# Gathering every third group of edge rows a second time in the aggregation of a graph-attention kernel

## The diff under test

The groups 6, 9, 12, ... 78 (25 of 81) are no longer written to `edge_rows` in the score stage. Their source indices are copied to a buffer of their own, `second_idx`, in the stage between. In the aggregation GpSimd gathers their rows from `xl_rows` again with four indirect DMAs each, straight into the slot, where SyncE loaded them before. GpSimd's additions of pieces are placed between these gathers. The waits on stores and loads are recounted. The core of the diff:

```diff
+def gathered_twice(g):
+
+    return g >= AGG_SLOTS and g % 3 == 0
+
+
+def kept_groups(g):
+
+    return len([i for i in range(g % SLOTS, g, SLOTS) if not gathered_twice(i)])
...
+    k.second_idx = ctx.enter_context(nc.sbuf_tensor("second_idx", [P, NG // 3 - 2, GP], I32))
...
-                    if g < NG:
+                    if g < NG and not gathered_twice(g):
                         keep(g)
...
-                    sp.wait_ge(s_kept[i], 16 * len(range(i, NG, GS)))
+                    sp.wait_ge(s_kept[i], 16 * kept_groups(i + GS * len(range(i, NG, GS))))
...
-                        pool.wait_ge(s_kept[g % GS], 16 * (g // GS))
+                        pool.wait_ge(s_kept[g % GS], 16 * kept_groups(g))
...
+                q.mark(nc.gpsimd.tensor_copy(k.second_idx[:, :, :], k.src_idx[:, 2 * AGG_SLOTS * GP // 2:NPAIR].rearrange("p (r w) -> p r w", w=3 * GP)[:, :, 0:GP]))
...
                 def load_edges(g):
-                    sp.wait_ge(s_agg, g - GS + 1)
-                    edge_load(sp, k, g)
+                    if not gathered_twice(g):
+                        sp.wait_ge(s_agg, g - GS + 1)
+                        edge_load(sp, k, g)
...
-                for p, (c, half) in enumerate(PIECES):
+                def add_piece(p):
+                    c, half = PIECES[p]
                     pool.wait_ge(s_piece, p + 1)
...
+                def gather_again(g):
+                    pool.wait_ge(s_agg, g - GS + 1)
+                    for q in range(GP):
+                        nc.gpsimd.indirect_dma_start(
+                            out=gath[:, g % GS, q, :], out_offset=None, in_=k.xl_rows,
+                            in_offset=bass.IndirectOffsetOnAxis(ap=k.second_idx[:, g // 3 - 2, q:q + 1], axis=0)
+                        ).then_inc(s_again[g // 3 % 2], 16)
+
+                for g in range(GS, NG + GS):
+                    if g < NG and gathered_twice(g):
+                        gather_again(g)
+                    for p in range(len(PIECES)):
+                        if ENDS_AT[p] + 1 == g - GS:
+                            add_piece(p)
...
-                    act.wait_ge(s_load[g % GS], 16 * (g // GS + 1))
+                    if gathered_twice(g):
+                        act.wait_ge(s_again[g // 3 % 2], 16 * GP * (g // GS))
+                    else:
+                        act.wait_ge(s_load[g % GS], 16 * (g // GS + 1))
```

More of the change, by code:

```diff
@@ L1600, in aggregate @@
         s_load = k.s_load
+        s_again = [sem(f"s_again{i}") for i in range(2)]
         s_weigh = sem("s_weigh")
@@ L1787, in weigh @@
                 def weigh(g):
-                    v.wait_ge(s_load[g % GS], 16 * (g // GS + 1))
+                    if gathered_twice(g):
+                        v.wait_ge(s_again[g // 3 % 2], 16 * GP * (g // GS))
+                    else:
+                        v.wait_ge(s_load[g % GS], 16 * (g // GS + 1))
                     rows = gath[:, g % GS, 0:DQ, 0:HID].rearrange("p q (h d) -> p q h d", h=HEADS)
```

## The program it belongs to

```python
xl = (x @ Wl).reshape(n, H, D)
xr = (x @ Wr).reshape(n, H, D)
msg = xl[src] + xr[dst]
act = jnp.where(msg > 0, msg, NEG_SLOPE * msg)
e = jnp.einsum('ehd,hd->eh', act, att)
m = jax.ops.segment_max(e, dst, num_segments=n)
p = jnp.exp(e - m[dst])
denom = jax.ops.segment_sum(p, dst, num_segments=n)
alpha = p / (denom[dst] + 1e-16)
out = jax.ops.segment_sum(alpha[..., None] * xl[src], dst, num_segments=n)
```

## Baseline

| | |
|---|---|
| Time, median of 3 (lowest to highest) | 1077.78 us (1077.64 to 1078.13) |
| Profiled execution: its time, its span | 1079.29 us, 1076.8 us |
| TensorE busy | 986.7 us, 92% |
| VectorE busy | 841.2 us, 78% |
| ScalarE busy | 651.6 us, 61% |
| GpSimd busy | 397.1 us, 37% |
| DMA traffic | 221.88 MB, mean 206 GB/s |
| Indirect gathers | x324, 343.0 us on GpSimd |
| DMA queues, share of 16 engines | q1 (hardware) 44.6%, q0 (software) 23.2% |

### Its profile

The page is one execution under the profiler, slowest core; times in us unless marked ns, Lnnn a source line. Parts: engine busy times, 40 slices in busy tenths (PEclk is TensorE's granted clock), DMA queues, the critical chain, the costliest instruction groups (busy, mean ns, idle before and its releaser), DMA issues. The chain is left out here.

```text
span 1076.8 us, 16771 instructions
## 1 busy us (share of the span) xinstructions
PE 986.7 (92%) x5105; PEld 806.0 (75%) x5105; DVE 841.2 (78%) x1399; ACT 651.6 (61%) x1435; POOL 397.1 (37%) x403
## 2 busy tenths in 40 slices
PE   2699879999999999999996799999999979999996
PEld 2586769999999999999994378888888434455443
DVE  5865567888888888888888787888875758887777
ACT  3264446666757667576664668898998235554542
POOL 0211677777777777777741100000000100000000
PEclk9789889999999999999998789999999989999999
DMA  9354588889888899898853679899986332343214
GB/s 241 59 189 113 164 250 254 271 263 289 255 275 277 276 287 294 274 286 270 286 158 121 217 221 318 260 269 282 304 270 205 112 98 68 105 99 104 66 20 76
DMA packets 109989, 221.88 MB, mean 206 GB/s; under 512 B 25825, under 2 KB 58170, under 8 KB 109794
## 3 DMA queue, kind: packets, MB, share of 16 engines
q1 hardware_dynamic: 89053, 158.63, 44.6%
q0 software_dynamic: 20496, 56.86, 23.2%
q10 hardware_dynamic: 356, 5.32, 1.5%
HBM read 157.79 MB, written 73.53 MB: 215 GB/s over the span
## 5 line engine op out<-in xcount | busy, mean ns | idle before, releaser
L997 POOL DMA_INDIRECT score_gath<-xl_rows,misc x324 | 343.0, 1058 | 102.5 <-issue 96.3
L1037 PE MATMUL score_ps_m<-x_hi,score_w_hi 128*128 128x416 f32 (+1 forms) x576 | 209.8, 364 | 1.3 <-DVE score_w_lo L1190 1.2
L1038 PE MATMUL score_ps_m<-x_lo,score_w_hi 128*128 128x416 f32 (+1 forms) x576 | 204.8, 356 | 0.0
L1039 PE MATMUL score_ps_m<-x_hi,score_w_lo 128*128 128x416 f32 (+1 forms) x576 | 204.6, 355 | 0.0
L1689 PE MATMUL ps_all<-agg_gath,agg_hot 128*125 128x256 f32 x648 | 182.8, 423 | 0.1
L1741 ACT ACTIVATE agg_gath<-agg_gath,prob 128x64 f32<-128x64 f32 x648 | 158.8, 337 | 9.6 <-DMA agg_gath<-edge_rows 9.3
L1169 DVE TENSOR_TENSOR score_zb<-score_gath,score_ps_x 128x1024 f32<-128x1024 f32 x81 | 98.8, 1219 | 72.5 <-PE score_ps_x L1020 63.0
L1691 PE MATMUL ps_all<-ext,agg_hot 128*125 128x18 f32 x324 | 118.8, 367 | 0.0
L1689 PEld LDWEIGHTS ps_all<-agg_gath,agg_hot 128*125 128x125 f32 x648 | 99.9, 192 | 21.1 <-issue 12.8
L2032 PE MATMUL ps_all<-mix_w,phi_c 128*125 128x512 f32 x240 | 109.0, 606 | 5.8 <-DVEq L2297 5.2
L1037 PEld LDWEIGHTS score_ps_m<-x_hi,score_w_hi 128*128 128x128 f32 x576 | 110.0, 191 | 3.4 <-issue 1.5
(11 more groups left out here) (331 smaller groups left out, 1617.0 us busy)
## 6 DMA issues: line engine op xcount, KB each, us to landing
edge_rows<-score_gath SPq DMA_DIRECT2D x81, 520.0 KB, 3.9
agg_gath<-edge_rows SPq DMA_DIRECT2D x81, 520.0 KB, 6.2
local_bc<-local_rows SPq DMA_DIRECT2D x40, 224.0 KB
score_gath<-xl_rows,misc POOLq DMA_INDIRECT x324, 4.5
xb_rows<-in_x ACTq DMA_DIRECT2D x1, 5000.0 KB, 19.1
phi_c<-phi_rows SPq DMA_DIRECT2D x10, 500.0 KB, 4.0
xb_rows<-in_L_mix_bo POOLq DMA_DIRECT2D x10, 500.0 KB, 7.1
x_bo<-xb_rows SPq DMA_DIRECT2D x10, 500.0 KB
```

The lines of the kernel that those rows point to most:

```text
L997: nc.gpsimd.indirect_dma_start(out=gath[:, g % GS, q, :], out_offset=None, in_=xl_rows, in_offset=bass.IndirectOffsetOnAxis(ap=src_idx[:, ...
L1037: pe.matmul(acc, w_hi[:, i % 2, kk, :], x_hi[:, kk, cols], start=(kk == 0), stop=False)
L1038: pe.matmul(acc, w_hi[:, i % 2, kk, :], x_lo[:, kk, cols], start=False, stop=False)
L1039: mm = pe.matmul(acc, w_lo[:, i % 2, kk, :], x_hi[:, kk, cols], start=False, stop=(kk == KC - 1))
```

## Timing with the edit

Run time went up by 2.4%.

| | before | changed |
|---|---|---|
| Time, median of 10 (lowest to highest) | 1077.75 us (1075.93 to 1079.32) | 1106.22 us (1093.22 to 1113.22) |
| Ratio, with its 95% interval | | 1.0235 (1.0203 to 1.0268) |
| Profiled execution: its time, its span | 1079.29 us, 1076.8 us | 1101.1 us, 1099.2 us |
| Busy TensorE, GpSimd | 986.7 us, 397.1 us | 990.0 us, 510.8 us |
| DMA traffic | 221.88 MB | 208.57 MB |

The kernel became 28.5 us slower, and it now scatters over 20 us where it scattered over 3.4 us. The profiled execution is one of the quicker ones of the changed kernel. The ratio leaves out the three of its ten executions that ran in the slow state (1109.88 to 1113.22 us); the median of the other seven is 1104.43 us, 26.7 us above the kernel before.

The account below looks back on a forecast made before the run. The prediction took TensorE to set the pace where the change acts. It summed 1077.8 us before, 0 us for the removed stores and 0.7 us of TensorE stalls to 1078.5 us, between 1076.8 and 1082.5 us.

Parts of the forecast that it names:

- no change within 0.2%: Whole kernel: time stays within 0.2% of the kernel before; chance 0.54, against 0.13 for faster and 0.33 for slower.
- GpSimd's 133 us of gathers fit into 216 us: Aggregation: GpSimd has room for 133 us of added gathers within the stage's 216 us.
- TensorE sets the pace: Score stage and aggregation: TensorE is busy for all 20.00 us of a stretch in each; 2.66 us per aggregation group.
- A gather leaves 4.7 us: Aggregation: slot free 13.3 us ahead, gathers landed after 8.6 us or so; 4.7 us left, ScalarE needing about 2 us.
- the stalls: Aggregation: TensorE stalls from the change, counted as 0.7 us in all.
- The price in the DMA engines: Aggregation: gathers cost 7.6 us more DMA time than loads in 216 us, most of it hidden behind the slots.
- the rival built on it (1084 us): Aggregation: DMA engines saturate, late gathers hold ScalarE, then TensorE; most of 7.6 us shows; slower by over 0.2%: 0.33.
- Nothing from the removed stores: Score stage: removing 25 of 81 stores and GpSimd's wait for them gives 0 us, as neither holds TensorE there.

## Afterwards

### Why the prediction was wrong

The prediction was 1078.5 us, between 1076.8 and 1082.5 us, and no change within 0.2% was its likeliest case; the measured time is 1106.22 us.

**The main cause, which the prediction did not have.** GpSimd worked through its instructions in the order of the program. The change puts its additions of linear-attention pieces behind waits for free slots and behind gathers of 5 to 6 us for each group. A piece was added up to 9.9 us after it was ready; in the kernel before it was never more than 0.9 us. There is one buffer for pieces, so ScalarE waited 34.1 us for additions where it had waited for none; its scaled rows came late, and TensorE waited 21.2 us and ran part of the stage at its lower clock (a granted clock of 0.50 between 802 and 804 us, behind its longest wait). With a second piece buffer as the only difference the kernel took 1079.89 us, against 1076.85 us for the kernel before in the same runs: 3.0 us were left of the 28.5 us.

The Trainium skill, "DMA: Bandwidth & Descriptors", section "Anatomy of one DMA — SWDGE (gpsimd) path", says that a wait on a semaphore happens on the issuing sequencer before dispatch. This case's trace agrees: GpSimd stood 3.69 us for a slot, and the bias and the piece behind that wait and its four gathers started only when they were through.

**The step that failed: "GpSimd's 133 us of gathers fit into 216 us."** The prediction took the new work of GpSimd as harmless because its sum was smaller than the stage. As a sum this was true: the gathers took 135.7 us (111.7 us busy and 24.0 us between them) of a stage of 247 us. It was the wrong question. What counted was what stood behind the gathers in the same order, who waited for it, and how long that one could wait. The trace of the kernel before had the answer open to see. This is the landing of all its additions of pieces:

```profile
DMA to landing us min/median/max: 3.9/8.3/10.7
```

Every addition started within a microsecond of its piece, and the pieces came 10.6 to 16.0 us apart. Every second addition stands right behind one of the bias: those seven landed after 9.1 to 10.7 us, the other seven after 3.9 to 7.6 us. So behind an addition with the bias 1.7 to 5.2 us were left before ScalarE came with the next piece, and with the change these additions started 1.5 to 9.9 us after their piece was ready. With GpSimd's waits in the changed places but nothing gathered the kernel took 1083.10 us, 6.3 us over the kernel before, though GpSimd was busy for only 17.8 us of the 222 us of the aggregation.

**TensorE sets the pace: right, but not safe.** It had waited 0.1 us for rows before, and the stage grew by as much as its waiting and its slower products came to: 20.3 us more idle and 7.7 us more busy in a stage 28.0 us longer. That a critical engine never waits says nothing about how little it takes to make it wait; the slack has to be looked for on the engines that feed it.

**A gather leaves 4.7 us: too much, and the stalls were put too low.** The prediction took 4.6 us for the landing of a gather and 0.7 us for TensorE's stalls from the change as a whole. In the aggregation a gather landed after 5.7 us at the median, and four took 5.7 us to issue (4 x (1117 + 300) ns), which by the prediction's own sum leaves 3.3 us of 13.3 us (13.3 - 3 x 1.42 - 5.7). With the second piece buffer, where late additions play no part, the aggregation still took 7.2 us more than before. TensorE's waits were then 6.6 us, all for one-hot matrices, which VectorE makes for each group behind the scaling of its rows; VectorE waited 38.9 us for gathers there, and 28.2 us for loads in the kernel before. That the kernel with the second buffer, at 1079.89 us, lies inside the predicted range is luck: the 7.2 us more in the aggregation stand against 5.8 us less ahead of it, where the prediction had 0.7 and 0 us.

**The price in the DMA engines, and the rival built on it (1084 us): not what happened.** The prediction named full DMA engines as the strongest way to a slower kernel. The view of tile agg_gath in the changed kernel, 620 to 860 us, has VectorE's wait for rows and the landing of loads and gathers:

```profile
DVE agg_gath L1826: 58.3, 21
...
DMA to landing us min/median/max: 2.7/5.4/11.7
```

VectorE waited twice as long as in the whole stage before (28.2 us). Yet the loads that were left, of the same 520 KB, landed after 5.6 us at the median and not 6.2 us, and in the same 20 us the DMA engines had more room:

```profile
core 0: us, PE busy (x) PEld busy (x) DVE busy (x) ACT busy (x) POOL busy (x), PEclk, DMA share, GB/s
...
300.00:320.00 20.00, 20.00 (x126) 19.79 (x125) 16.25 (x23) 11.04 (x18) 15.42 (x16) 1.00 0.78 244
...
700.00:720.00 20.00, 17.57 (x97) 14.35 (x95) 13.82 (x20) 15.86 (x61) 10.59 (x10) 1.00 0.84 238
```

The share fell from 0.92 to 0.84 in the stretch of the aggregation, with TensorE, VectorE and ScalarE all less busy: they waited for an order of work. Over the whole aggregation the share was 0.90 of 219.5 us before, 0.82 of 247.5 us in the changed kernel and 0.88 of 226.7 us with the second buffer. That is 198, 203 and 199 us of DMA time, so where the prediction counted 7.6 us of DMA time for the gathers over the loads, the stage had 2 to 5 us more, as far as two digits tell. And a second buffer removes no transfer, yet left only 3.0 us of the loss.

**Nothing from the removed stores: a miss of some 3 us.** These are the queues of the changed kernel between 200 and 500 us (packets, MB, share of 16 engines):

```profile
q1 hardware_dynamic: 31922, 43.46, 46.7%
q0 software_dynamic: 10622, 29.45, 34.9%
```

The hardware queue moved 43.46 MB where it had moved 53.24 MB. The score stage, from its first projection product to its last, took 449.1 to 449.4 us in the four kernels without these stores that were traced, and 450.4 and 451.5 us in the two with them; from there to the first product of the aggregation it took 48.8 to 51.0 us against 52.3 and 52.5 us. That is 1.0 to 2.4 us at the first place and 1.3 to 3.7 us at the second. The prediction had 0 us. No run removed the stores alone, so that the stores do it was not tried by itself.

**What stays open.** That waits alone give 6.3 us and waits with gathers 28.5 us fits a loop: a late TensorE frees slots late, so GpSimd waits 68.5 us for slots, issues gathers and additions later, and makes ScalarE later again. This was argued from the trace; no run cut the loop at that place. The same loop would explain why the time scatters over 20 us, and that is not shown either. No run moved the bias away from the pieces, though seven of ScalarE's eight waits were for an addition behind it.

### What to carry to other kernels

Before giving an idle engine more work, list what it already does in the stage, who waits for each item and through how many buffers, and work out how late each item comes behind the new waits; its idle share says nothing on that. A wait for a free slot was not harmless here even alone: with other work behind it on the same engine it cost 6.3 us. And one more buffer for the input of the delayed item was worth more than an earlier place in the order: with the second buffer 3.0 us were left of 28.5 us, with the additions moved forward 9.9 us, as GpSimd then stood waiting for pieces with gathers behind it.

### What the runs showed of the hardware

An idle time of TensorE inside a steady stage cost more than itself. Around the restart after two waits of about 5 us the granted clock was 0.72 and 0.60 in 6 us, and two products took 1.01 to 1.21 us and not 0.69 us. Of two shorter waits one was followed by the same (2.35 us, a granted clock of 0.72) and one was not (2.43 us, 1.00). In the whole stage the products with the gathered rows were busy for 6.7 us more.

A transfer that adds to DRAM was slower to land right behind another. In the kernel before, seven pieces of 250 KB issued right behind 500 KB of bias landed after 9.1 to 10.7 us, and the seven without the bias ahead of them after 3.9 to 7.6 us.
